# Cross attentions with 16 heads of 8: the value matmuls of a half batch issued in two parts each, at other places among scores, row units and output projection

## The chip, the cores and the metric

The kernel runs on one core of a Trainium2 chip. The time is device microseconds of that core for one execution of the whole program: four decoder layers of self attention, cross attention and a mixture of experts, in float32. Engines are named as the profile names them: PE is TensorE's matmuls, PEld its weight loads, DVE the vector engine, ACT the scalar engine, POOL GpSimd, SP SyncE.

## The reference, cut to what matters

The activations x are 16 x 256 x 128, the context 16 x 64 x 128. Of the twelve sublayers two are changed, the cross attentions of layers 0 and 2. Both have 16 heads of 8. The one of layer 0 (its q, k, v and output weights have a low-rank part that is folded into them first):

```python
att = jnp.einsum('bhtd,bhsd->bhts', q, k) * (1.0 / np.sqrt(D))      # D = 8
mask = jnp.tril(jnp.ones((T, S), bool))                             # T = 256, S = 64
att = jnp.where(mask, att, -jnp.inf)
att = jax.nn.softmax(att, axis=-1)
y = jnp.einsum('bhts,bhsd->bhtd', att, v)
y = y.transpose(0, 2, 1, 3).reshape(Bsz, T, C)
return lora_linear(y, Wp, bp, Ap, Bp)
```

The one of layer 2 has no mask, multiplies q and k by tables of positions, and takes part only for the 64 rows of each batch with the highest router score; the kernel computes all 256 rows and multiplies the output by the score where the rank is under 64, and by zero elsewhere:

```python
top_w, top_idx = jax.lax.top_k(rw, C)                               # C = 64
...
scores = jnp.einsum('bhcd,bhsd->bhcs', q, k) / jnp.sqrt(jnp.float32(d))
att = jnp.einsum('bhcs,bhsd->bhcd', jax.nn.softmax(scores, axis=-1), v)
...
out = jnp.zeros_like(query_seq).at[jnp.arange(B)[:, None], top_idx].set(src)
```

## The kernel before, in words

Both sublayers are built by `cross_attention_small` (L1697) from the class `Cross` (L1448). Each engine has its instructions in an order written out by hand, and engines wait for each other only by semaphores. A list of phases runs through the 16 batches as a pipeline without a hardware loop: in one phase `ph.norm` is three batches ahead, `ph.tokens` two, `ph.rows` one, `ph.quads` is the current one and `ph.late` the one before. So one phase does for five different batches, on TensorE: transposes of the normalised tokens (L254), the query projection (L1528), four "row units" (L1557), scores in two steps (L1608, L1612, L1617), values in two steps (L1645), the transposes of the attention output (L1666), the output projection (L1678) and the transposes of the maxima (L1589). A step s of 0 or 1 holds 8 of the 16 heads; "half a batch" in this text is one such step.

- A row unit u (`pe_unit`, L1557, and the mask matmul L1560 for u of 0 and 1 in layer 0) computes scores with queries on partitions, for half of the rows (t = u // 2) and half of the heads (gp = u % 2). The vector engine takes the maxima from it (L1569). Its matmuls read 32 rows of the array each: units 0 and 2 use row groups 0 and 1, units 1 and 3 row groups 2 and 3. After unit 3 the vector engine negates the maxima and splits them in two bf16 parts (`dve_pair`, L1577 to L1580), and TensorE transposes these (`pe_max`, L1589).
- Scores of step s (`pe_scores`) are computed anew with keys on partitions, into `st_bank`: the maxima are added by a selecting matmul (L1608), the mask in layer 0 (L1612), then the products (L1617). They too read 32 rows each: step 0 uses row groups 0 and 1, step 1 row groups 2 and 3. The scalar engine turns a whole step into probabilities with one exponential (L1626) into `probs_T`, of which there are two buffers.
- Values of step s (`pe_values`) are 8 matmuls: the weights are 128 columns of probabilities on 128 partitions, and 18 columns stream (two heads of 8 values and a one each). Together they count up `pv_done` once.
- Results other than scores and values go through two `work` banks that are opened in turn; a bank is opened when the reader of the one two openings earlier has signalled (`Order.open`).
- In layer 2 the vector engine has more to do in each phase: after unit 2 it normalises the tokens, ranks the router scores (L1859 to L1868), adds the weighted output to x (L1692) and only then takes the maxima of unit 3.

The order on TensorE is the part of `cross_attention_small` from L1752 on.

Of the kernel before, what the change touches and what calls it, by code (L numbers as in the profile page):

```python
# [14 lines left out]
P = 128  # L15
B, S, D, SC = 16, 256, 128, 64
H = 16
TILES = B * S // P
QT = S // P
# [228 lines left out]
def pe_turn_tokens(m, pe, order, name, tiles, norms):  # L248

    if norms:  # L250
        pe.wait_ge(m.sem.xn_ready, norms)
    bank = order.open(pe, name)
    for t in range(tiles):
        last = m.nc.tensor.transpose(bank[:, t * P:(t + 1) * P], m.xn[:, t, :], m.ident[:, :])  # L254
    last.then_inc(m.sem.work_full, 1)
# [53 lines left out]
class Heads:  # L309
# [181 lines left out]
    def pe_values(self, pe, k, bi, s):  # L491
        m, nc = self.m, self.m.nc
        n = k * self.steps + s
        pe.wait_ge(m.sem.exp_done, n + 1)
        if n >= 2:
            pe.wait_ge(m.sem.o_free, n - 1)
        for i in range(0, self.step, 2 if self.paired else 1):
            h = s * self.step + i
            for t in range(QT):
                if self.paired:  # L500
                    b, c = self.regions[i // 2][0:2]
                    at = (t * self.step + i) * (self.hd + 1)
                    last = nc.tensor.matmul(m.o_banks[n % 2][:, at:at + 2 * (self.hd + 1)],
                                            self.PT[:, n % 2, b, c + t * P:c + (t + 1) * P],
                                            self.V[:, bi, h // 2].rearrange("p a e -> p (a e)"), start=True, stop=True)
                    continue
                parts = [(b, c + t * P - q0, j) for b, c, ii, j, q0, nq in self.regions
                         if ii == i and q0 <= t * P < q0 + nq]
                if self.causal and len(self.keys) == 2 and t == 0:
                    parts = [x for x in parts if x[2] == 0]  # L510
                at = (t * self.step + i) * (self.hd + 1)
                for x, (b, c, j) in enumerate(parts):
                    mk = self.keys[j]
                    last = nc.tensor.matmul(m.o_banks[n % 2][:, at:at + self.hd + 1],
                                            self.PT[0:mk, n % 2, b, c:c + P],
                                            self.V[0:mk, bi, j, self.kvh(h), :],
                                            start=(x == 0), stop=(x == len(parts) - 1))
        last.then_inc(m.sem.pv_done, 1)
# [929 lines left out]
class Cross:  # L1448
# [178 lines left out]
                               m.st_bank[:, :, :].rearrange("p b c -> p (b c)"), ACT.Exp, scale=self.scale  # L1627
                               ).then_inc(m.sem.exp_done, 1)

    def pe_values(self, pe, order, ph, s):  # L1630
        m, nc = self.m, self.m.nc
        k = ph.quads.n
        n, e = k * self.STEPS + s, self.HD + 1
        pe.wait_ge(m.sem.exp_done, n + 1)
        if s == 0 and k >= 2:
            pe.wait_ge(m.sem.o_free, k - 1)
        if n == 0:
            order.copied(pe, ("v", 0))
            order.copied(pe, ("v", 1))
        for a in range(2):  # L1640
            for i in range(2):
                p = 2 * (2 * s + a) + i
                for t in range(QT):
                    at = (t * H + 2 * p) * e
                    last = nc.tensor.matmul(m.o_banks[ph.quads.bi][:, at:at + 2 * e],  # L1645
                                            self.PT[:, n % 2, a, i * S + t * P:i * S + (t + 1) * P],
                                            self.V[:, k, p, :, :].rearrange("p a e -> p (a e)"), start=True, stop=True)
        last.then_inc(m.sem.pv_done, 1)

# [45 lines left out]
def cross_attention_small(m, held, low=None, table=None, router=False):  # L1697


    nc, sem = m.nc, m.sem  # L1700
    with ExitStack() as ctx:
# [3 lines left out]
        heads = Cross(m, sb, causal=low is not None)  # L1705
# [14 lines left out]
        def emit(phases):  # L1720
            order = Order(m)
            with nc.Block() as block:
                @block.tensor
                def _(pe):
                    def start():
                        held.wait(pe)
                        if low is not None:
                            bank = order.open(pe, "low")
                            for n, k in enumerate((0, 1, 1, 2)):
                                last = nc.tensor.matmul(bank[:, n * P:(n + 1) * P], held["a"][:, k, :], held["bT"][:, n, :],  # L1730
                                                        start=True, stop=True)
                            last.then_inc(sem.work_full, 1)
                            order.copied(pe, "low")
                        heads.pe_keys(pe, order, w)
                        if low is not None:
                            pe.wait_ge(sem.ctx_ready, 1)
                            bank = order.open(pe, "bias")
                            nc.tensor.matmul(bank[:, 0:P], wide_bv[:, :], w.o, start=True, stop=False)
                            nc.tensor.matmul(bank[:, 0:P], m.ones[0:1, 0:P], held["bo"][:, :], start=False, stop=True
                                             ).then_inc(sem.work_full, 1)  # L1740

                    def route(ph):
                        if ph.tokens.n == 0:
                            pe.wait_ge(sem.ctx_ready, 1)
                        bank = order.open(pe, ("router", ph.tokens.n))
                        nc.tensor.matmul(bank[:, 0:S], rwide[:, :], m.xT[:, 0:S], start=True, stop=True).then_inc(sem.work_full, 1)

                    start()
                    for ph in phases:
                        if ph.tokens:  # L1750
                            pe_turn_tokens(m, pe, order, ("xT", ph.tokens.n), QT, ph.norms_before)
                        if ph.rows:  # L1752
                            heads.pe_unit(pe, order, ph, 0)
                        if ph.tokens:
                            heads.pe_query(pe, order, ph, w)
                        if ph.quads:
                            heads.pe_scores(pe, order, ph, 0)
                        if ph.tokens and router:
                            route(ph)
                        if ph.late:  # L1760
                            heads.pe_turn_out(pe, order, ph)
                        if ph.rows:
                            heads.pe_unit(pe, order, ph, 1)
                        if ph.quads:
                            heads.pe_scores(pe, order, ph, 1)
                        if ph.rows:
                            heads.pe_unit(pe, order, ph, 2)
                        if ph.quads:
                            heads.pe_values(pe, order, ph, 0)
                        if ph.late:  # L1770
                            heads.pe_out(pe, order, ph, w)
                        if ph.rows:
                            heads.pe_unit(pe, order, ph, 3)
                        if ph.quads:
                            heads.pe_values(pe, order, ph, 1)
                        if ph.rows:
                            heads.pe_max(pe, order, ph)

# [1895 lines left out]
```

## Time and profile before

| | us |
|---|---|
| median of 3 runs | 6287.87 |
| lowest, highest | 6282.65, 6297.63 |
| the profiled execution | 6319.67 |
| its span, first to last instruction | 6317.9 |
| TensorE busy in the span | 5678.6 (90%) |
| vector engine busy | 2966.9 (47%) |
| scalar engine busy | 2225.4 (35%) |

The profile is one execution of the whole program. Busy shares are averages over twelve sublayers with different limits, so the changed ones have to be read by themselves: layer 0's cross attention fills about 575 to 895 us of the span with full phases, layer 2's about 4366 to 4660 us. PEclk is the share of full speed that TensorE's clock was granted. In a timeline a row merges neighbouring instructions of one line; each f32 matmul appears as two instructions, and each has a weight load of its own, so the 8 value matmuls of a step are a row "x16".

### The profile page before, as it was taken

What the parts mean: (1) busy time and instruction counts of PE and PEld (TensorE: products, weight loads), DVE (VectorE), ACT (ScalarE), POOL (GpSimd) and SP (SyncE); (2) the same over time, 40 slices, a digit from 0 to 9 for tenths busy, and PEclk for the clock granted to TensorE, in tenths of its full rate; (3) what the DMA queues carried; (4) which work ended last, traced back from release to release, by engine and by line L of the source; (5) the groups of instructions that cost most, each with busy time, mean ns of one, the idle gap of its engine ahead of it and who ended that gap; (6) DMA issues with size and microseconds to landing.
All of it is one profiled execution on the core that took longest, in us unless ns stands there. A gap on an engine that the chain in (4) does not pass through costs nothing. (4 is left out here: it accounts for less than half of the span.)

```text
span 6317.9 us, 74273 instructions
## 1 busy us (share of the span) xinstructions
PE 5678.6 (90%) x28194; PEld 3155.5 (50%) x28194; DVE 2966.9 (47%) x6274; ACT 2225.4 (35%) x3920; POOL 995.2 (16%) x1422
## 2 busy tenths in 40 slices
PE   6999989999799799999997978888989967997999
PEld 2445654444354455555553335555754435884443
DVE  4663323332566455545544545555545533444443
ACT  1332114444233354444442434442123312332443
POOL 1221000000122133333330014441000000000000
PEclk8996559999799899999998989997569977998999
DMA  2000000000000000000000000000000010000000
GB/s 71 1 0 1 1 1 0 1 0 0 17 1 0 1 1 1 1 1 1 1 1 15 1 33 1 1 1 1 1 1 0 0 44 0 0 0 1 1 0 14
DMA packets 9846, 34.16 MB, mean 5 GB/s; under 512 B 1196, under 2 KB 6828, under 8 KB 8516
## 3 DMA queue, kind: packets, MB, share of 16 engines
q1 hardware_dynamic: 8784, 28.17, 1.2%
q8 instruction: 205, 3.36, 0.2%
q10 hardware_dynamic: 756, 1.80, 0.1%
q14 instruction: 101, 0.83, 0.0%
HBM read 27.87 MB, written 2.10 MB: 5 GB/s over the span
## 5 line engine op out<-in xcount | busy, mean ns | idle before, releaser
L2899 PE MATMUL expert_sum<-hidden,L_ffn_weights 128*128 128x512 f32 (+1 forms) x1600 | 857.0, 619 | 0.0
L3054 DVE TENSOR_TENSOR hidden<-hidden,weight_wide 128x512 f32<-128x512 f32 (+1 forms) x736 | 508.1, 691 | 709.8 <-ACT hidden L2979 701.3
L2979 ACT ACTIVATE hidden<-hidden_up,L_ffn_weights 128x512 f32<-128x512 f32 x576 | 395.8, 687 | 633.6 <-PE hidden_up L2880 633.5
L2880 PE MATMUL hidden_up<-tokens_T,L_ffn_weights 128*128 128x512 f32 x1152 | 600.1, 604 | 0.0
L2899 PEld LDWEIGHTS expert_sum<-hidden,L_ffn_weights 128*128 128x128 f32 (+1 forms) x1600 | 282.3, 192 | 309.4 <-issue 276.9
L2880 PEld LDWEIGHTS hidden_up<-tokens_T,L_ffn_weights 128*128 128x128 f32 x1152 | 221.9, 194 | 274.3 <-issue 246.7
L2102 ACT ACTIVATE probs_T<-scores_T 128x1024 f32<-128x1024 f32 (+1 forms) x256 | 235.8, 921 | 314.8 <-PE scores_T L2090 313.9
L805 ACT ACTIVATE probs_T<-scores_T 128x1536 f32<-128x1536 f32 x128 | 185.7, 1450 | 428.5 <-PE scores_T L787 428.5
L737 DVE TENSOR_REDUCE negmax<-work 128x4 f32<-128x1024 f32 (+1 forms) x192 | 233.5, 1219 | 173.7 <-PE work L728 173.7
L3046 DVE TENSOR_TENSOR hidden<-hidden_up,gate 128x512 f32<-128x512 f32 (+1 forms) x224 | 154.5, 690 | 310.8 <-ACT gate L2974 310.4
L787 PE MATMUL scores_T<-Q_slots,QK_T 32*128 32x512 f32 x768 | 297.8, 657 | 0.0
L2142 PE MATMUL values<-probs_T,V 128*64 128x256 f32 (+1 forms) x2048 | 251.5, 366 | 50.9 <-ACT attn_out_T L2171 49.2
L2090 PE MATMUL scores_T<-QT,KT 64*128 64x256 f32 (+1 forms) x2048 | 258.7, 373 | 29.4 <-PEq L128 13.5
L2974 ACT ACTIVATE gate<-hidden_up 128x512 f32<-128x512 f32 (+1 forms) x224 | 133.7, 597 | 423.1 <-PE hidden_up L2877 423.0
L724 PE MATMUL work<-K_slots,QK_T 32*128 32x512 f32 x768 | 275.8, 710 | 7.3 <-DVE negmax L737 7.3
L2124 POOL TENSOR_TENSOR probs_added<-probs_T 128x512 f32<-128x512 f32 x128 | 168.6, 1317 | 701.3 <-ACT probs_T L2102 671.2
L2041 DVE TENSOR_REDUCE negmax<-work 128x2 f32<-128x640 f32 x256 | 199.0, 819 | 126.6 <-PE work L2012 126.6
L1645 PEld LDWEIGHTS values<-V,probs_T 128*128 128x128 f32 x1024 | 223.3, 330 | 40.3 <-issue 40.3
L2090 PEld LDWEIGHTS scores_T<-QT,KT 64*128 64x128 f32 x2048 | 193.1, 193 | 93.7 <-issue 59.5
L2876 PE MATMUL hidden_up<-tokens_T,L_ffn_weights 128*128 128x512 f32 (+1 forms) x448 | 234.0, 604 | 0.6 <-DVE hidden L3046 0.6
L2877 PE MATMUL hidden_up<-tokens_T,L_ffn_weights 128*128 128x512 f32 (+1 forms) x448 | 232.2, 600 | 0.0
L243 POOL TENSOR_SCALAR rstd<-mean_var 128x2 f32<-128x2 f32 (+1 forms) x136 | 31.2, 229 | 1275.7 <-DVE mean_var L228 801.9
(445 smaller groups left out, 10070.9 us busy)
## 6 DMA issues: line engine op xcount, KB each, us to landing
L_ffn_weights<-L_ffn_weights_dram SPq DMA_DIRECT2D x1, 5244.0 KB, 17.2
L_ffn_weights<-L_ffn_weights_dram SPq DMA_DIRECT2D x1, 4184.0 KB, 18.0
L_ffn_weights<-L_ffn_weights_dram SPq DMA_DIRECT2D x1, 3108.0 KB, 14.5
L_ffn_weights<-L_ffn_weights_dram SPq DMA_DIRECT2D x1, 2276.0 KB, 9.3
L_xattn_weights<-L_xattn_weights_dram SPq DMA_DIRECT2D x1, 2124.0 KB, 8.6
L_xattn_weights<-L_xattn_weights_dram SPq DMA_DIRECT2D x1, 2115.0 KB, 7.7
out_dram<-X SPq DMA_DIRECT2D x1, 2048.0 KB, 8.7
L_attn_weights<-L_attn_weights_dram SPq DMA_DIRECT2D x1, 1184.5 KB, 5.2
```

What stands on the lines that cost most here:

```text
L724: nc.tensor.matmul(bank[:, a * 512:(a + 1) * 512], self.QK[g, bi, 0, t * P:(t + 1) * P], self.Ks[g, j0:j0 + nj, 0:nk], start=True, stop=False)
L737: nc.vector.tensor_reduce(own, bank[:, :].rearrange("p (a j k) -> p a j k", a=2, k=nk), AX.X, ALU.max).then_inc(order.free(("rows", fi, u) ...
L787: return nc.tensor.matmul(m.st_bank[:, bank, :], self.QK[self.group(g), bi, 1, q0:q0 + P], self.Qs[self.group(g), bi, j:j + nj, q0:S], sta ...
L2090: last = nc.tensor.matmul(m.st_bank[:, a, c:c + nq], self.kt(bi, p, a, k0, P), self.QT[self.half(a), bi, p, q0:q0 + nq], start=not self.ct ...
L2102: nc.scalar.activation(self.PT[:, n % 3, :, 0:cols], m.st_bank[:, :, 0:cols], ACT.Exp, scale=self.scale).then_inc(m.sem.exp_done, 1)
L2142: last = nc.tensor.matmul(m.o_bank[self.half(a), q0:q0 + nq], self.V[:, bi, x, h * self.HD:(h + 1) * self.HD], self.PT[:, n % 3, a, c:c + ...
L2876: nc.tensor.matmul(m.up_banks[2 * (j % 2)][0:x.rows, :], x.gate, mine, start=True, stop=True)
L2877: nc.tensor.matmul(m.up_banks[2 * (j % 2) + 1][0:x.rows, :], x.up, mine, start=True, stop=True).then_inc(sem.hidden_full, 1)
L2880: nc.tensor.matmul(m.up_banks[j % 4][0:x.rows, :], x.up, mine, start=True, stop=True).then_inc(sem.hidden_full, 1)
L2899: nc.tensor.matmul(m.y_banks[g % 2][:, :], x.down, hidden[0:x.rows, j % RING, :], start=c == 0 and down_bias is None, stop=c == N - 1).the ...
L2979: nc.scalar.activation(hidden[0:x.rows, j % RING, :], m.up_banks[j % 4][0:x.rows, :], x.act, bias=0.0 if x.bias is None else x.bias).then_ ...
L3054: nc.vector.tensor_tensor(own, own, wide[0:x.rows, n % 3, :], ALU.mult).then_inc(sem.scaled, 1)
```

## The change

`pe_values` gets a further argument `a` and issues only the 4 matmuls of one half of the step. The waits stand before the first half (a = 0), the signal behind the second (a = 1), so that `pv_done` counts as before. The four parts of a phase are placed anew: (0,0) before scores of step 1, (0,1) behind them, (1,0) behind the output projection and before unit 3, (1,1) behind unit 3. Nothing else is altered; no other engine's order changes.

```diff
-    def pe_values(self, pe, order, ph, s):
+    def pe_values(self, pe, order, ph, s, a):
         m, nc = self.m, self.m.nc
         k = ph.quads.n
         n, e = k * self.STEPS + s, self.HD + 1
-        pe.wait_ge(m.sem.exp_done, n + 1)
-        if s == 0 and k >= 2:
+        if a == 0:
+            pe.wait_ge(m.sem.exp_done, n + 1)
+        if s == 0 and a == 0 and k >= 2:
             pe.wait_ge(m.sem.o_free, k - 1)
-        if n == 0:
+        if n == 0 and a == 0:
             order.copied(pe, ("v", 0))
             order.copied(pe, ("v", 1))
-        for a in range(2):
-            for i in range(2):
...
+        for i in range(2):
...
-        last.then_inc(m.sem.pv_done, 1)
+        if a == 1:
+            last.then_inc(m.sem.pv_done, 1)
...
                         if ph.rows:
                             heads.pe_unit(pe, order, ph, 1)
                         if ph.quads:
+                            heads.pe_values(pe, order, ph, 0, 0)
                             heads.pe_scores(pe, order, ph, 1)
+                            heads.pe_values(pe, order, ph, 0, 1)
                         if ph.rows:
                             heads.pe_unit(pe, order, ph, 2)
-                        if ph.quads:
-                            heads.pe_values(pe, order, ph, 0)
                         if ph.late:
                             heads.pe_out(pe, order, ph, w)
+                        if ph.quads:
+                            heads.pe_values(pe, order, ph, 1, 0)
                         if ph.rows:
                             heads.pe_unit(pe, order, ph, 3)
                         if ph.quads:
-                            heads.pe_values(pe, order, ph, 1)
+                            heads.pe_values(pe, order, ph, 1, 1)
                         if ph.rows:
                             heads.pe_max(pe, order, ph)
```

TensorE in a phase of layer 0, from unit 1 to the transposes of the maxima, before (L1557 with L1560 is unit 1, the next L1557 unit 2, the last one unit 3; L1678 the output projection):

```order
818 L1557 MATMUL work<-K_slots,QT 128x256 x2
819 L1560 MATMUL work<-mask_rows,identb 128x256 x2
820 L1608 MATMUL scores_T<-negmax_T,sel_pair 128x256 x4
821 L1612 MATMUL scores_T<-mask_pair,identb 128x2x128 x2
822 L1617 MATMUL scores_T<-QT,K_slots 128x256 x4
823 L1557 MATMUL work<-K_slots,QT 128x256 x2
824 L1645 MATMUL values<-V,probs_T 128x18 x8
825 L1678 MATMUL work<-L_xattn_weights,attn_out_T 128x128 x2
826 L1557 MATMUL work<-K_slots,QT 128x256 x2
827 L1645 MATMUL values<-V,probs_T 128x18 x8
828 L1589 MATMUL work<-identb,negmax_pair 128x128 x2
```

and the same stretch now:

```order
822 L1557 MATMUL work<-K_slots,QT 128x256 x2
823 L1560 MATMUL work<-mask_rows,identb 128x256 x2
824 L1645 MATMUL values<-V,probs_T 128x18 x4
825 L1608 MATMUL scores_T<-negmax_T,sel_pair 128x256 x4
826 L1612 MATMUL scores_T<-mask_pair,identb 128x2x128 x2
827 L1617 MATMUL scores_T<-QT,K_slots 128x256 x4
828 L1645 MATMUL values<-V,probs_T 128x18 x4
829 L1557 MATMUL work<-K_slots,QT 128x256 x2
830 L1679 MATMUL work<-L_xattn_weights,attn_out_T 128x128 x2
831 L1645 MATMUL values<-V,probs_T 128x18 x4
832 L1557 MATMUL work<-K_slots,QT 128x256 x2
833 L1645 MATMUL values<-V,probs_T 128x18 x4
```

Two runs of 8 have become four of 4; scores of step 1 and unit 2, neighbours before, now have a value part between them, and only 4 value matmuls stand between unit 3 and the transposes of the maxima.

TensorE in a phase of layer 2, where there is no mask, before:

```order
5108 L1557 MATMUL work<-K_slots,QT 128x256 x2
5109 L1608 MATMUL scores_T<-negmax_T,sel_pair 128x256 x4
5110 L1617 MATMUL scores_T<-QT,K_slots 128x256 x4
5111 L1557 MATMUL work<-K_slots,QT 128x256 x2
5112 L1645 MATMUL values<-V,probs_T 128x18 x8
5113 L1678 MATMUL work<-L_xattn_weights,attn_out_T 128x128 x2
```

and now:

```order
5147 L1557 MATMUL work<-K_slots,QT 128x256 x2
5148 L1645 MATMUL values<-V,probs_T 128x18 x4
5149 L1608 MATMUL scores_T<-negmax_T,sel_pair 128x256 x4
5150 L1617 MATMUL scores_T<-QT,K_slots 128x256 x4
5151 L1645 MATMUL values<-V,probs_T 128x18 x4
5152 L1557 MATMUL work<-K_slots,QT 128x256 x2
5153 L1679 MATMUL work<-L_xattn_weights,attn_out_T 128x128 x2
```

Here unit 1, the scores and unit 2 stood in one row without a matmul on the full array between them; now there is a value part on either side of the scores.

## Rows read from the trace of the kernel before

**Rows 1.** The page: an engine's busy time, its share of the span, instructions.
```profile
PE 5678.6 (90%) x28194; PEld 3155.5 (50%) x28194; DVE 2966.9 (47%) x6274; ACT 2225.4 (35%) x3920; POOL 995.2 (16%) x1422
```
**Rows 2.** Busy time by stretch: layer 0's full phases, then layer 2's.
```profile
core 0: us, PE busy (x) PEld busy (x) DVE busy (x) ACT busy (x) POOL busy (x), PEclk, DMA share, GB/s
575.00:895.00 320.00, 317.89 (x1405) 208.69 (x1404) 90.99 (x269) 47.92 (x74) 21.47 (x39) 0.50 0.00 1
4366.00:4660.00 294.00, 292.03 (x1308) 214.69 (x1308) 145.14 (x410) 47.62 (x74) 13.11 (x26) 0.50 0.00 1
```
**Rows 3.** Waits in 575 to 895 us: total us, times, longest.
```profile
PEld scores_T L1608 <- DVE negmax L1569: 8.5, 13, 0.7
```
**Rows 4.** Timeline of weight loads, layer 0: start, us, what, count, idle before.
```profile
640.86 0.13 PEld L1608 LDWEIGHTS scores_T<-negmax_T,sel_pair 32*128 32x128 bf16 x4 [0.41 <-issue]
...
641.94 0.29 PEld L1617 LDWEIGHTS scores_T<-QT,K_slots 32*128 32x128 f32 x2 [0.41 <-issue]
641.97 0.29 PEld L1557 LDWEIGHTS work<-K_slots,QT 32*128 32x128 f32 x2
...
643.95 3.49 PEld L1645 LDWEIGHTS values<-V,probs_T 128*128 128x128 f32 x16 [0.65 <-issue]
647.32 0.97 PEld L1678 LDWEIGHTS work<-L_xattn_weights,attn_out_T 128*128 128x128 f32 x4
648.51 0.50 PEld L1557 LDWEIGHTS work<-K_slots,QT 32*128 32x128 f32 x4 [0.23 <-issue]
649.67 3.49 PEld L1645 LDWEIGHTS values<-V,probs_T 128*128 128x128 f32 x16 [0.65 <-issue]
652.89 0.32 PEld L1589 LDWEIGHTS work<-identb,negmax_pair 128*128 128x128 bf16 x2
```
**Rows 5.** The same view, layer 0's first phase with values, no projection in it.
```profile
581.87 3.49 PEld L1645 LDWEIGHTS values<-V,probs_T 128*128 128x128 f32 x16 [0.65 <-issue]
585.40 0.51 PEld L1557 LDWEIGHTS work<-K_slots,QT 32*128 32x128 f32 x4
```
**Rows 6.** Timeline of all engines, a phase of layer 2, from unit 1 on.
```profile
4502.00 0.51 PEld L1557 LDWEIGHTS work<-K_slots,QT 32*128 32x128 f32 x4 [0.43 <-ACT router_rows L1810]
...
4503.02 0.63 PE L1608 MATMUL scores_T<-negmax_T,sel_pair 32*128 32x256 bf16 x4
...
4503.44 0.63 PE L1617 MATMUL scores_T<-QT,K_slots 32*128 32x256 f32 x2
...
4503.45 0.80 PE L1557 MATMUL work<-K_slots,QT 32*128 32x256 f32 x2
4503.87 0.63 PE L1617 MATMUL scores_T<-QT,K_slots 32*128 32x256 f32 x2
...
4505.28 0.29 PEld L1645 LDWEIGHTS values<-V,probs_T 128*128 128x128 f32 x1 [0.65 <-issue]
```
**Rows 7.** Timeline of ACT and DVE in the phase of rows 4.
```profile
644.07 1.02 ACT L1626 ACTIVATE probs_T<-scores_T 128x1024 f32<-128x1024 f32 x1 [4.11 <-PE scores_T L1617]
...
649.79 0.69 DVE L1569 TENSOR_REDUCE negmax<-work 128x8 f32<-128x512 f32 x1 [0.74 <-PE work L1557]
...
651.03 0.31 DVE L1580 COPY negmax_pair<-negmax_pair 128x96 bf16<-128x96 bf16 x2
```
**Rows 8.** Timeline of DVE in the phase of rows 6.
```profile
4505.53 0.69 DVE L1569 TENSOR_REDUCE negmax<-work 128x8 f32<-128x512 f32 x1
...
4509.19 0.16 DVE L1868 SCALAR_TENSOR_TENSOR router_score<-rank,router_score 128x2 f32<-128x2 f32 x1
4510.03 0.61 DVE L1692 SCALAR_TENSOR_TENSOR X<-work,router_score,X 128x128 f32<-128x128 f32 x2 [0.67 <-PE work L1678]
```
**Rows 9.** Busy time by stretch, as rows 2: layer 0's keys, what follows, a phase's beginning.
```profile
554.30:557.50 3.20, 3.20 (x56) 2.99 (x52) 0.00 (x0) 1.45 (x3) 0.00 (x0) 1.00 0.02 8
557.60:561.00 3.40, 1.58 (x7) 0.77 (x6) 1.57 (x8) 1.78 (x4) 1.76 (x3) 1.00 0.00 0
...
589.80:593.20 3.40, 3.35 (x14) 1.80 (x14) 1.54 (x4) 0.38 (x1) 0.00 (x0) 0.50 0.00 0
```

More of the change, by code:

```diff
@@ L1633, in pe_values @@
         n, e = k * self.STEPS + s, self.HD + 1
-        pe.wait_ge(m.sem.exp_done, n + 1)
-        if s == 0 and k >= 2:
+        if a == 0:
+            pe.wait_ge(m.sem.exp_done, n + 1)
+        if s == 0 and a == 0 and k >= 2:
             pe.wait_ge(m.sem.o_free, k - 1)
-        if n == 0:
+        if n == 0 and a == 0:
             order.copied(pe, ("v", 0))
             order.copied(pe, ("v", 1))
-        for a in range(2):
-            for i in range(2):
[L1642 to L1647, printed above, removed]
-        last.then_inc(m.sem.pv_done, 1)
+        for i in range(2):
+            p = 2 * (2 * s + a) + i
+            for t in range(QT):
+                at = (t * H + 2 * p) * e
+                last = nc.tensor.matmul(m.o_banks[ph.quads.bi][:, at:at + 2 * e],
+                                        self.PT[:, n % 2, a, i * S + t * P:i * S + (t + 1) * P],
+                                        self.V[:, k, p, :, :].rearrange("p a e -> p (a e)"), start=True, stop=True)
+        if a == 1:
+            last.then_inc(m.sem.pv_done, 1)
     def dve_values(self, dve, link, ph):
```

## The prediction

> **What bounds the kernel now.** I first looked up where the changed lines run. They belong to two of twelve layers, the cross attentions of layers 0 and 2, which take about 320 and 294 us of the 6317.9 us span. The table by stretch [rows 2] says the same of both: TensorE is busy 317.9 of 320 us and 292.0 of 294, the vector engine 91 and 145, the scalar engine 48 each. So TensorE is the bound, and it runs at half rate: the granted clock reads 0.50, which is 1.2 GHz of 2.4, in both, while the page gives TensorE 90% of the whole span [rows 1]. The waits inside the stages are small: the largest that holds up weight loads and names another engine is 8.5 us in 13 pieces [rows 3]. There is therefore next to nothing on TensorE that a new order could fill. What counts is how many microseconds the same matmuls need in the new order, and whether the clock changes.
>
> Next I read one phase of layer 0 in the timeline of weight loads [rows 4]. Each f32 matmul appears as two instructions, so 8 value matmuls are the "x16" rows. From the start of one group to the start of the next:
> - 16 value instructions to the output projection: 643.95 to 647.32, 3.37 us, 0.21 us each. This is the pace of loading 128 columns of probabilities; the 18 columns that stream take no time beside it.
> - output projection to row unit 3: 1.20. Row unit 3 to the second value run: 1.15. That run to the maxima's transposes: 3.22.
> - scores of step 1, from their first load at 640.86 to the first value load at 643.95: 3.09. In this stretch lies **row unit 2 as well**: its loads start at 641.97, 0.03 us after those of the scores. The scores use rows 64 to 127 of the array (groups 2 and 3), unit 2 rows 0 to 63 (groups 0 and 1), and the two run at once. Unit 2 costs nothing today. Layer 2 shows it too: unit 2's matmuls start at 4503.45, within the scores [rows 6].
>
> **The change part by part.** Per phase TensorE still does 32 value instructions, two scores, four row units and one projection; nothing is added but order.
>
> *Unit 2 alone.* The value part (0,1) now stands between scores 1 and unit 2. Value matmuls take all 128 rows, so unit 2 can't start beside the scores any more. It will stand between two full-array groups, as unit 3 does today: +1.15 us [rows 4]. Bounds: 0.86 (the bare streaming of its two instructions per row group, at the step of 0.43 us from 4503.44 to 4503.87 [rows 6]) and 1.20.
>
> *Value runs in pieces.* A run pays at its ends where it meets a group of 32-row matmuls. 16 instructions between two such groups take 3.53 us (581.87 to 585.40 [rows 5]) against 3.37 where the next group is a full-array one, whose weights are loaded ahead. Eight fewer at 0.21 give 1.82 for a part with row-group work on both sides. A part behind a full-array group has its first load hidden: half of 3.37, 1.69. A part before the maxima: 3.22 - 1.71 = 1.51. Layer 0: part (0,0) stands behind unit 1's mask matmul, 1.69; (0,1) 1.82; (1,0) behind the projection, 1.69; (1,1) 1.51. Sum 6.71 against 3.37 + 3.22 = 6.59 now: +0.12. In layer 2 there is no mask; unit 1 flows into the scores now, 1.02 us from 4502.00 to 4503.02 [rows 6], and will need unit 3's 1.15 and then a part of 1.82: 1.95 + 1.82 + 1.69 + 1.51 = 6.97, +0.38. The projection comes after unit 2 instead of after values: its load is no longer ahead, but its seam with the next group is; I leave it at 1.20 (bounds 1.15 and 1.35).
>
> The row and a rule differ here. The rows show a value run's loads 0.21 us apart though each matmul is recorded longer than that, so a load for all rows does run beside a matmul on all rows. The Trainium skill (TensorE: Matmul & The Clock Gate, "The mechanism" of packing small matmuls) says weight loads overlap running matmuls only when the row group differs. By that rule no value load would be hidden inside a run, cutting a run would cost nothing, and the +0.12 and +0.38 would go, which takes 7.5 us off the sum. The trace does not agree with it.
>
> *The wait before the maxima.* The transposes of the negated maxima wait for the vector engine, which works on them from unit 3 on. Today the 3.22 us of values cover that. Layer 0: from unit 3's load (648.51) to the end of the last copy (651.03 + 0.31) is 2.83 us [rows 4, 7]; TensorE will now be there after 1.15 + 1.51 = 2.66. A new wait of 0.17. Layer 2 is worse, since the vector engine does unit 2's maxima, the normalising, the router's ranks, the residual and then unit 3 strictly in order, and unit 2 now comes late. From unit 2's load: 1.28 to its reduction (as for unit 3 in layer 0, 648.51 to 649.79), 3.82 to the end of the ranks (4505.53 to 4509.19 + 0.16), 0.61 for the residual, 1.55 for unit 3's reduction and the pair (as 649.79 to 651.34 in layer 0) [rows 4, 7, 8]: 7.26 and small gaps, 7.3. TensorE: unit 2 1.15, projection 1.20, part 1.69, unit 3 1.15, part 1.51: 6.70. A new wait of 0.6. Behind it on TensorE's queue stand the next phase's token transposes and unit 0. Bounds: none, and 1.5 if the vector engine is held up once more.
>
> *Waits that move.* Part (0,0) waits for the first exponential; scores 1 waited for the same one in the same place, so this is free. Part (1,0) waits for the second: it starts at 644.07, 0.12 us after the first load behind the scores, and takes 1.02 [rows 7], and TensorE has part (0,1), unit 2 and the projection before it, over 4 us. Free. The values' bank and the probabilities' buffers are given back earlier, which nobody waits for.
>
> *Sum.* Layer 0: 1.15 + 0.12 + 0.17 = 1.44 us; layer 2: 1.15 + 0.38 + 0.6 = 2.13. Of the 16 phases with scores 15 have units and scores together (in the last there is no unit to be overlapped, and the cuts cancel). 15 x (1.44 + 2.13) = 54 us. On the profiled execution: 6319.7 + 54 = 6373. That execution is 0.5% above the median of the runs, 6287.9, on which 54 us make **6341 us**, 0.85% slower.
>
> **The rivals.**
>
> *The clock rises in these stages: faster.* The granted clock went from 0.50 to 1.00 where TensorE had just had keys and values as matmuls on many rows and columns without a pause (554.3 to 557.5: 56 of them), and fell after a stretch with TensorE busy 1.58 of 3.40 us [rows 9]. Long runs of 18-column matmuls are the emptiest thing in these stages, and the change spreads them. Were the clock at 1.00 in both, TensorE's 610 us would halve, and the vector engine's chain (145 us of 294 in layer 2) would keep some of it: some 200 us less, **about 6090**. Against it: the fullest stretch of a phase, from the maxima's transposes to unit 1 (589.8 to 593.2 is inside it), is the same in both orders, and its repetitions never raised the clock in 614 us [rows 2, 9]. The change only thins what lies outside it, unit 2 beside the scores above all. And each stage enters at 0.50. It decides if shorter empty stretches alone let the clock rise. The Trainium skill (TensorE: Matmul & The Clock Gate, "Why this matters for your kernels") asks only that TensorE be kept busy without gaps for the full rate; by that both stages should run at it already, and the trace speaks against that.
>
> *Unit 2's loss is made up: no change.* If the overlap with the scores was worth less than unit 2's stand-alone time, because both share something, and the vector engine's covers hold, only the seams are left: 15 x 0.5 = 8 us, **6296**. Against it: the scores step by 0.43 us with unit 2's matmuls running beside them [rows 6], and four such steps and a seam make up the stretch to the value load; unit 2 adds nothing to it.
>
> *The vector engine's chain sets layer 2: slower still.* If ranks and maxima make TensorE wait 1.5 us in each of 15 phases, and the projection costs 0.15 more in both layers: 54 + 13.5 + 4.5 = 72, **6360**. For it: the vector engine is busy half of layer 2 [rows 2].
>
> *Only the bare overlap is lost*: 0.85 a phase, seams and waits hidden: 26 us, **6314**.
>
> **How the numbers follow.** Forecast 0.65, with its own spread of 6325 to 6355; chain 0.13, bare overlap 0.09, no change 0.06, clock 0.07. A measurement of this kernel can tell about 0.2% (12.6 us) from no change. The clock and the no-change cases are the 0.13 left out of the range or at its edge; the range goes from 6308, under the bare overlap, to 6368, above the chain. Faster: the clock, 0.07. Same: 0.06. Slower: 0.87.
>
> **What would show it.** In the changed profile: granted clock 0.50 in both layers; unit 2's load about 1.8 us after the first value load behind the scores, alone, and 1.15 before the projection's; "x8" rows of value loads, four a phase; the maxima's transposes (L1589) idle before on the negmax pair, 0.1 to 0.2 us in layer 0 and about 0.6 in layer 2; both stages longer, by about 22 and 32 us. A granted clock above 0.50 in steady phases, or unit 2 starting beside any score matmul, would make the prediction wrong.

## The result, and the profile after

The changed kernel takes 6352.92 us (median of 7 runs, 6323.94 to 6363.57) against 6295.64 (7 runs, 6282.65 to 6323.03): a ratio of 1.008, 95% interval 1.0053 to 1.0108. It is slower by 57 us where 54 were forecast; the interval stands for 33 to 68 us.

The span of the profiled execution grew by only 24 us, 6317.9 to 6341.9, so the two spans must not be subtracted. The changed stages have to be read by themselves. The same view as [rows 2], each stage from its first value matmul to its last, for the kernel before and then the changed one:

```profile
581.90:898.80 316.90, 315.38 (x1390) 209.53 (x1388) 90.09 (x265) 46.81 (x72) 20.54 (x37) 0.50 0.00 1
4369.60:4662.20 292.60, 290.63 (x1300) 214.76 (x1298) 143.23 (x404) 46.91 (x72) 12.67 (x25) 0.50 0.00 1
```
```profile
572.70:906.90 334.20, 332.67 (x1406) 221.34 (x1406) 90.16 (x270) 46.85 (x72) 21.55 (x39) 0.50 0.00 1
4364.20:4687.50 323.30, 315.19 (x1315) 223.22 (x1314) 144.02 (x410) 46.95 (x72) 13.15 (x26) 0.50 0.00 1
```

By these rows layer 0 grew by 17.3 us and layer 2 by 30.7, 48 together. About 5 of the 48 come from where the count starts: the first value part now stands ahead of the scores of step 1, so the rows of the changed kernel hold 16 and 15 more matmuls (the count behind the busy time). Counted from the first load of the selecting matmul (L1608) to the last load of the output projection, with 1432 and 1338 matmuls in both kernels, the stages take 327.3 and 302.3 us before and 341.5 and 330.9 now: **14.2 and 28.6 more, 43 together**. TensorE's busy time grew by the same 14.2 in layer 0 and by 22.5 in layer 2; the remaining 6.1 of layer 2 are waiting. The granted clock is 0.50 in all four rows. What the rows above leave of the span, 5708.4 and 5684.4 us, is nearly all code that the change doesn't touch; over the eleven profiled executions of this study it lies between 5656 and 5710 us. That is the scatter of one execution, and 24 us are well inside it.

One phase of layer 0 in the changed kernel, weight loads, the view of [rows 4]:

```profile
637.43 0.13 PEld L1560 LDWEIGHTS work<-mask_rows,identb 128*128 128x128 bf16 x2 [0.65 <-issue]
637.62 1.83 PEld L1645 LDWEIGHTS values<-V,probs_T 128*128 128x128 f32 x8
639.49 0.13 PEld L1608 LDWEIGHTS scores_T<-negmax_T,sel_pair 32*128 32x128 bf16 x4
...
640.57 1.36 PEld L1617 LDWEIGHTS scores_T<-QT,K_slots 32*128 32x128 f32 x8 [0.41 <-issue]
642.58 1.78 PEld L1645 LDWEIGHTS values<-V,probs_T 128*128 128x128 f32 x8 [0.65 <-issue]
644.40 0.50 PEld L1557 LDWEIGHTS work<-K_slots,QT 32*128 32x128 f32 x4
645.55 0.93 PEld L1679 LDWEIGHTS work<-L_xattn_weights,attn_out_T 128*128 128x128 f32 x4 [0.65 <-issue]
646.36 1.83 PEld L1645 LDWEIGHTS values<-V,probs_T 128*128 128x128 f32 x8
648.23 0.51 PEld L1557 LDWEIGHTS work<-K_slots,QT 32*128 32x128 f32 x4
649.38 1.78 PEld L1645 LDWEIGHTS values<-V,probs_T 128*128 128x128 f32 x8 [0.65 <-issue]
651.10 0.13 PEld L1589 LDWEIGHTS work<-identb,negmax_pair 128*128 128x128 bf16 x2
```

The scores take 2.01 us from 640.57 to 642.58, exactly what they took in [rows 4] with unit 2 beside them (641.94 to 643.95). Unit 2 now stands alone from 644.40 to the projection's load at 645.55 and costs 1.15. Nothing waits before the maxima's transposes at 651.10. In layer 2 something does; the same view, and the vector engine in the same phase:

```profile
4500.37 1.83 PEld L1645 LDWEIGHTS values<-V,probs_T 128*128 128x128 f32 x8
4502.24 0.51 PEld L1557 LDWEIGHTS work<-K_slots,QT 32*128 32x128 f32 x4
4503.39 1.78 PEld L1645 LDWEIGHTS values<-V,probs_T 128*128 128x128 f32 x8 [0.65 <-issue]
4505.73 0.13 PEld L1589 LDWEIGHTS work<-identb,negmax_pair 128*128 128x128 bf16 x2 [0.56 <-DVE negmax_pair L1580]
```
```profile
4503.41 0.16 DVE L1871 SCALAR_TENSOR_TENSOR router_score<-rank,router_score 128x2 f32<-128x2 f32 x1
4503.60 0.61 DVE L1693 SCALAR_TENSOR_TENSOR X<-work,router_score,X 128x128 f32<-128x128 f32 x2
4504.13 0.68 DVE L1569 TENSOR_REDUCE negmax<-work 128x8 f32<-128x512 f32 x1
...
4505.36 0.31 DVE L1580 COPY negmax_pair<-negmax_pair 128x96 bf16<-128x96 bf16 x2
```

The vector engine goes from the ranks to the residual to unit 3's maxima without a pause, and TensorE waits 0.56 us for it: the chain that the prediction described. (The row counts from the end of the last value load. By the steps of 0.21 us between value loads the transposes could have been loaded at 4505.11 instead of 4505.73, so the phase loses 0.6.)

### The profile page after: what moved, and what is told of

Same layout as the page of the kernel before. It is cut to its first block and busy times, and to the rows that moved or that the text cites. A ratio compares the mean times of both kernels' runs of the same rounds, so it can differ in the third digit from the quotient of the medians.

```text
span 6341.9 us, 74273 instructions
## 1 busy us (share of the span) xinstructions
PE 5693.6 (90%) x28194; PEld 3165.9 (50%) x28194; DVE 2967.1 (47%) x6274; ACT 2226.7 (35%) x3920; POOL 997.8 (16%) x1422
## 5 line engine op out<-in xcount | busy, mean ns | idle before, releaser
L2093 PE MATMUL scores_T<-QT,KT 64*128 64x256 f32 (+1 forms) x2048 | 256.4, 370 | 29.5 <-PEq L128 13.5
L1569 DVE TENSOR_REDUCE negmax<-work 128x8 f32<-128x512 f32 x128 | 88.4, 690 | 382.3 <-PE work L1557 283.5
L1645 PE MATMUL values<-V,probs_T 128*128 128x18 f32 x1024 | 234.8, 375 | 1.6 <-ACT probs_T L1626 1.6
L2879 PE MATMUL hidden_up<-tokens_T,L_ffn_weights 128*128 128x512 f32 (+1 forms) x448 | 234.5, 605 | 0.7 <-DVE hidden L3049 0.7
```

What stands on the lines that cost most here:

```text
L2093: last = nc.tensor.matmul(m.st_bank[:, a, c:c + nq], self.kt(bi, p, a, k0, P), self.QT[self.half(a), bi, p, q0:q0 + nq], start=not self.ct ...
L2879: nc.tensor.matmul(m.up_banks[2 * (j % 2)][0:x.rows, :], x.gate, mine, start=True, stop=True)
```

## The experiments

Theory A is the prediction's: what costs is unit 2's lost place beside the scores, then the wait in layer 2, with small seams. Theory B puts the loss on the cutting of the value runs. Theory C is the clock: shorter empty stretches would keep it up. The measure is the phase, from one set of maxima's transposes to the next; at a granted clock of 0.50 twelve or thirteen of them in a row agree within 0.02 us, while times of whole runs scatter by tens of us. All phases in one table, with the median time beside that of the kernel before on the same chip:

| kernel | layer 0 | layer 2 | us, kernel before |
|---|---|---|---|
| before | 21.04 | 19.53 | |
| changed | 21.95 | 21.47 | 6352.9, 6295.6 |
| unit 2 back beside the scores | 20.69 | 19.59 | 6294.9, 6292.4 |
| only step 1's values cut | 20.87 | 19.36 | 6298.1, 6292.4 |
| before, unit 2 moved only | 22.31 | 21.24 | 6352.6, 6292.9 |
| changed, ranks late | 21.95 | 20.86 | 6356.8 (one execution), 6292.9 |
| unit 1 beside scores 0 | 19.75 | 18.25 | 6230.3, 6292.9 |
| and unit 3 behind unit 2 | 19.32 | 17.81 | 6244.9, 6292.9 |
| units 1 and 3 beside scores 0 | 18.87 | 17.85 | 6180.9, 6297.0 |

**Unit 2 put back.** In the changed kernel:

```diff
                             heads.pe_scores(pe, order, ph, 1)
-                            heads.pe_values(pe, order, ph, 0, 1)
                         if ph.rows:
                             heads.pe_unit(pe, order, ph, 2)
+                        if ph.quads:
+                            heads.pe_values(pe, order, ph, 0, 1)
```

> The changed kernel with one step put back: value part (0,1) stands behind row unit 2 instead of before it, so unit 2 is next to the scores of step 1 again. Theory A (the loss is unit 2's lost overlap): unit 2's loads start within 0.1 us of the scores' in both layers, and a phase is 1.15 us shorter in layer 0 than the changed kernel's 21.95 us, and some 0.16 more since part (0,1) now ends at the projection: 20.6 to 20.8, below the 21.04 of the kernel before. Layer 2: 21.47 less 1.3 less the wait of 0.56 before the maxima, as unit 2's maxima and the ranks come earlier: 19.5 to 19.7. Time about the kernel before's, 6290 to 6300. Theory B (the loss is the cutting itself, four runs instead of two): a phase stays at 21.7 or more in layer 0 and 21.2 in layer 2, and the time at 6340 or more.

Measured: 20.69 and 19.59 us a phase, both in theory A's ranges; ratio to the kernel before 0.9995 (0.9973 to 1.0016). Its layer 0, weight loads:

```profile
641.02 0.29 PEld L1617 LDWEIGHTS scores_T<-QT,K_slots 32*128 32x128 f32 x2 [0.41 <-issue]
641.05 0.29 PEld L1557 LDWEIGHTS work<-K_slots,QT 32*128 32x128 f32 x2
...
643.03 1.78 PEld L1645 LDWEIGHTS values<-V,probs_T 128*128 128x128 f32 x8 [0.65 <-issue]
644.69 0.97 PEld L1679 LDWEIGHTS work<-L_xattn_weights,attn_out_T 128*128 128x128 f32 x4
```

Unit 2 starts 0.03 us after the scores again, inside the same 2.01 us. All four value parts are still there; layer 0 is even 0.35 us a phase below the kernel before, and layer 2 is 0.06 above it. Theory B falls: the cuts don't cost what the change lost.

**Only step 1's values cut.** The order before, except `pe_values(1, 0)` behind the projection and `pe_values(1, 1)` behind unit 3.

> The kernel before with only the values of step 1 cut: part (1,0) behind the output projection, unit 3, part (1,1); the values of step 0 stand in one run behind unit 2 as before. Theory A (a run behind a full-array group starts with its loads hidden, seams are small): layer 0's phase about 0.2 us under the 21.04 of the kernel before, layer 2's 19.4 to 19.7 (0.2 less, and up to 0.3 of a wait before the maxima, since only 1.7 us of values cover it); time 6285 to 6297. Theory B (each cut costs): a phase longer by 0.3 us or more in both layers, 6305 or more.

Measured: 20.87 and 19.36, each 0.17 under the kernel before, ratio 0.9995 (0.9973 to 1.0016). The gain of 15 x 0.34 = 5 us can't be seen in whole runs: the median, 6298.1, is even 1 us above the range. By the phases a value part behind the projection is a small gain.

**Unit 2 moved alone.** In the kernel before, with whole value runs:

```diff
                             heads.pe_scores(pe, order, ph, 1)
-                        if ph.rows:
-                            heads.pe_unit(pe, order, ph, 2)
                         if ph.quads:
                             heads.pe_values(pe, order, ph, 0)
+                        if ph.rows:
+                            heads.pe_unit(pe, order, ph, 2)
```

> The kernel before, values uncut, with one step moved: row unit 2 stands behind the values of step 0 instead of behind the scores of step 1. Theory A (unit 2 beside the scores is free, alone it costs 1.15 us): a phase longer by 1.15 for unit 2 and 0.16 for a value run that now ends at 32-row matmuls, 1.2 to 1.3 in all: 22.3 us in layer 0 (21.04 before), 20.8 in layer 2 (19.53 before), perhaps some tenths more in layer 2 if the ranks come too late; time +37 to +45 us. Theory B (cutting the value runs costs, unit 2's place doesn't): phases within 0.2 us of the kernel before, time within 6 us.

Measured: 22.31 in layer 0, 1.27 above the kernel before; 21.24 in layer 2, 0.4 above the 20.8, and the wait that makes up the difference stands in its row:

```profile
4442.67 0.13 PEld L1589 LDWEIGHTS work<-identb,negmax_pair 128*128 128x128 bf16 x2 [0.37 <-DVE negmax_pair L1580]
```

Time 6352.6, ratio 1.0089 (1.0055 to 1.0122). This one step, with nothing cut, makes the kernel as slow as the change did: 2.98 us in the two phases together, against 2.85. The time is 60 us over the kernel before, above the 37 to 45 that were expected; 15 x 2.98 = 45 is what the phases give, and the interval, 35 to 77 us, holds both.

**Ranks behind the maxima.** The changed kernel, `ranks(ph)` on the vector engine moved from ahead of `dve_out` to behind `dve_max`; TensorE's order untouched.

> The changed kernel with the vector engine's ranks of layer 2 put behind the negated maxima of unit 3 and their copy; TensorE's order is untouched. If the wait before the transposes of the maxima comes from the vector engine's chain of unit 2, normalising, ranks, residual and unit 3: the wait of 0.56 us goes, layer 2's phase falls from 21.47 to 20.8 to 20.95 us, layer 0's stays at 21.95. If something else sets it, layer 2's phase stays.

Measured: 20.86 in layer 2, 0.61 less, and 21.95 in layer 0. The wait was the vector engine's chain; with the ranks moved it is gone. This kernel was executed once, in 6356.8 us, so only its phases are used.

**The clock, pushed once.** Both orders, with 36 extra matmuls in the third batch of each layer:

```diff
+                        if ph.quads and ph.quads.n == 2:
+                            pe.wait_ge(sem.exp_done, ph.quads.n * heads.STEPS)
+                            for c in range(36):
+                                nc.tensor.matmul(m.st_bank[:, c % 2, 0:256], m.identb[:, :], m.onesb[:, 0:256],
+                                                 start=True, stop=True)
                         if ph.quads:
                             heads.pe_scores(pe, order, ph, 0)
```

> The changed kernel with 36 extra bf16 matmuls of 128 rows, 128 weight columns and 256 streamed columns, once in each of the two layers, before the scores of step 0 of the third batch. They write into the scores' bank, which the scores then overwrite. They test whether the stage can run at the full clock once it is there. Theory A (nothing in a phase holds the clock up in either order): granted clock 1.00 for some us around the burst, then 0.50 again within one or two phases; time within 10 us of the changed kernel's. Theory C (the emptier stretches are what brings the clock down, and the new order has shorter ones): the clock stays at 1.00 for many phases with this order, a phase of layer 0 falls from 21.95 to 11 to 14 us, and the time falls by 50 to 250 us; with the old order it doesn't.

> The kernel before with the same 36 extra matmuls in the same place. Theory A: granted clock 1.00 around the burst, then 0.50 again within one or two phases; time within 10 us of the kernel before. Theory C: the same here, while the new order keeps the full clock. If this order keeps it as well, the order doesn't matter to the clock and both layers merely never reached it.

Measured, layer 0, busy time by stretch (columns as in rows 2), the changed order and then the old one:

```profile
616.00:626.00 10.00, 10.00 (x83) 7.23 (x83) 1.33 (x5) 2.31 (x3) 0.93 (x2) 1.00 0.00 0
626.00:629.00 3.00, 3.00 (x16) 2.46 (x12) 1.57 (x4) 0.00 (x0) 0.72 (x1) 0.51 0.00 0
640.00:680.00 40.00, 39.90 (x173) 26.77 (x170) 12.56 (x38) 5.06 (x9) 3.31 (x6) 0.50 0.00 0
```
```profile
592.00:602.00 10.00, 10.00 (x85) 6.82 (x83) 3.05 (x9) 2.31 (x3) 1.66 (x3) 1.00 0.00 0
602.00:605.00 3.00, 3.00 (x16) 3.00 (x17) 1.38 (x5) 0.00 (x0) 0.00 (x0) 0.55 0.00 0
605.00:640.00 35.00, 34.91 (x156) 21.25 (x155) 10.87 (x32) 6.33 (x10) 3.15 (x6) 0.50 0.00 1
```

The clock went to 1.00, stayed there for some 10 us, and was at 0.50 again in the same phase, with both orders; every later phase of layer 0 had the old length. TensorE never stopped meanwhile: it is busy 10.00 of 10.00 us before the clock falls and 3.00 of 3.00 behind. Layer 2 shows the same, with 7 us at 1.00 in the changed order and 10 in the old one. Theory C falls: the new order keeps the clock up no longer than the old one. Each kernel was executed once: 6363.5 and 6295.4 us, 11 above the changed kernel's median and 3 above the old one's, both within the scatter of their kernels.

**Unit 1 beside the scores of step 0.** If theory A holds, the same overlap can be had a second time. Unit 1 uses row groups 2 and 3, the scores of step 0 groups 0 and 1. From the order with step 1's values cut:

```diff
                         if ph.quads:
                             heads.pe_scores(pe, order, ph, 0)
+                        if ph.rows:
+                            heads.pe_unit(pe, order, ph, 1)
                         if ph.tokens and router:
                             route(ph)
                         if ph.late:
                             heads.pe_turn_out(pe, order, ph)
-                        if ph.rows:
-                            heads.pe_unit(pe, order, ph, 1)
```

> The order with only the values of step 1 cut (20.87 and 19.36 us a phase), and row unit 1 moved from behind the attention output's transposes to directly behind the scores of step 0. Unit 1 reads row groups 2 and 3, these scores 0 and 1. Theory A (32-row matmuls of other row groups run beside the scores for nothing): unit 1's loads start within 0.1 us of the scores', and a phase falls by 0.9 to 1.15 us in both layers, less up to 0.3 where scores of step 1 then wait for the first exponential: 19.7 to 20.1 in layer 0 and 18.2 to 18.6 in layer 2; time 6255 to 6275. If the overlap needs something that only step 1 has, the phases stay within 0.1 us of 20.87 and 19.36.

Measured: 19.75 and 18.25 us at a clock of 0.50, as forecast, and 6230.3 us, ratio 0.990 (0.9868 to 0.9932). That is 25 us under the range, and something else came with the overlap. Its layer 0, three neighbouring phases by stretch, and weight loads at the beginning of the middle one:

```profile
632.50:652.20 19.70, 19.49 (x96) 13.36 (x100) 6.34 (x19) 3.21 (x5) 1.66 (x3) 0.50 0.00 1
652.20:667.20 15.00, 14.36 (x96) 9.63 (x100) 6.34 (x19) 3.17 (x5) 1.66 (x3) 0.73 0.01 2
667.20:687.00 19.80, 19.59 (x96) 13.46 (x100) 6.34 (x19) 3.21 (x5) 1.66 (x3) 0.50 0.00 0
```
```profile
651.99 0.29 PEld L1617 LDWEIGHTS scores_T<-QT,K_slots 32*128 32x128 f32 x2 [0.41 <-issue]
652.02 0.29 PEld L1557 LDWEIGHTS work<-K_slots,QT 32*128 32x128 f32 x2
...
653.63 0.11 PEld L1560 LDWEIGHTS work<-mask_rows,identb 128*128 128x128 bf16 x2 [0.33 <-issue]
```

The middle phase has the same 96 matmuls and takes 15.0 us instead of 19.7. The granted clock rose within it, while the scores of step 0 and unit 1 ran side by side: it reads 0.50 from 650.0 to 653.1, with TensorE busy 3.10 of 3.10 us, and 1.00 from 653.3 to 660.0. It was at 0.50 again from 660.2 on. It happened in 2 of 14 phases of layer 0 and 3 of layer 2, and in no steady phase of the kernels above, the pushed ones aside. In the profiled execution these five phases are 18 us shorter than their neighbours, most of the 25.

**Unit 3 directly behind unit 2 as well**, and the values of step 1 whole behind the projection.

> As the kernel with unit 1 beside the scores of step 0, and unit 3 moved to directly behind unit 2, so that no 32-row matmul stands between value runs; values of step 0, output projection, values of step 1. Unit 3 reads the scores' row groups 2 and 3, so it can't run beside them but needs no seam: its 1.15 us become 0.85, and one seam of 0.16 goes; and the maxima are ready long before they are wanted. A phase 0.3 to 0.5 us below the kernel with unit 1 beside the scores of step 0: 19.3 to 19.7 in layer 0, 17.8 to 18.2 in layer 2; time 5 to 15 us lower. Against it: unit 3's bank is freed only after the vector engine's ranks and residual in layer 2, and the projection waits for unit 2's bank; if that binds, layer 2 gains nothing or loses.

Measured: 19.32 and 17.81 us a phase, both in the ranges, so putting unit 3 there, and with it leaving the values of step 1 uncut, is worth 0.43 and 0.44. The time, 6244.9 (0.9928, 0.9906 to 0.9951), isn't below the last kernel's: in its profile one phase of layer 0 and three of layer 2 saw the full clock, and how many do differs from run to run.

**Units 1 and 3 beside the scores of step 0.** TensorE's order is now transposes, unit 0, query, scores 0, unit 3, unit 1, router, transposes of the output, scores 1, unit 2, values 0, projection, values 1, maxima. The vector engine takes unit 3's maxima ahead of unit 1's:

```diff
                             heads.dve_slots(dve, order, ph)
                         if ph.rows:
+                            heads.dve_unit(dve, order, ph, 3)
                             heads.dve_unit(dve, order, ph, 1)
...
                         if ph.rows:
-                            heads.dve_unit(dve, order, ph, 3)
                             heads.dve_pair(dve, link, order, ph)
```

> The kernel with units 1 and 3 moved, taken one step on: unit 3 stands directly behind the scores of step 0, ahead of unit 1, and the vector engine takes its maxima before unit 1's (the values of step 0 are one run behind unit 2, the values of step 1 one run behind the projection). The scores of step 0 stream for 1.7 us on row groups 0 and 1, units 3 and 1 together 1.7 us on groups 2 and 3. Theory A: both units are free beside the scores, and a phase loses the 0.85 us that unit 3 still cost: 18.4 to 18.7 us in layer 0 and 16.9 to 17.3 in layer 2 where the clock is at 0.50 (19.32 and 17.81 with unit 3 behind unit 2); more phases than before see a granted clock of 1.00, since less time passes with few matmuls at work. Time 6200 to 6225. Against it: unit 3 waits for unit 0's bank and unit 1 for the query's, which the vector and scalar engines give back late; a wait of 0.5 us or more at either would leave the phases at 19.3 and 17.8.

Measured: 6180.89 us, ratio 0.981 (0.9774 to 0.9847): the best of the study, below the range. Phases at 0.50 are 18.87 and 17.85 us, 0.2 and 0.6 above the ranges. Against the kernel with unit 3 behind unit 2 layer 0 gained 0.45 of the 0.85, and layer 2 nothing (17.81 there): the banks take it back, as the case against it said. In layer 0 the transposes of the attention output wait for the vector engine to free unit 3's bank, 6.8 us in 14 phases, where the kernel with unit 3 behind unit 2 has no such wait. In layer 2 it is the router's matmul that waits for this bank:

```profile
4403.62 0.50 PEld L1747 LDWEIGHTS work<-xT,router_wide 128*128 128x128 f32 x2 [1.40 <-DVE negmax L1569]
```

But 10 of 14 phases of layer 0 saw the full clock for about half of their time: the first took 12.6 us, the nine others 13.5 to 13.9. In layer 2 four did for a shorter part and took 15.7 to 15.8. Its two stages, from the first value matmul to the last:

```profile
577.40:808.10 230.70, 222.01 (x1386) 151.31 (x1384) 87.22 (x264) 48.40 (x72) 20.97 (x38) 0.66 0.00 1
4252.10:4511.00 258.90, 245.50 (x1296) 189.38 (x1294) 141.27 (x402) 47.06 (x72) 11.15 (x24) 0.53 0.00 1
```

Layer 0 went from 316.9 us to 230.7 with the same matmuls in another order (1390 and 1386 of them in the two rows), at a mean granted clock of 0.66 for 0.50. Of the 116 us that this kernel gains on the one before, 15 x (2.17 + 1.68) = 58 are what its phases at 0.50 give; most of the rest goes with the raised clock.

## Why the prediction was right

The sign, the place and the two main causes were right, and the time came out near: 57 us measured, 54 forecast. The phases show that the terms were 11 us too dear in sum. Point by point:

- **Unit 2 alone, 1.15 us.** Measured 1.15 (644.40 to 645.55). It is the largest term; putting the unit back takes the loss away, and moving it alone makes the kernel before as slow as the change. It carries 15 x 2 x 1.15 = 34 us.
- **The wait before the maxima.** Layer 2: 0.6 forecast, 0.56 in the row and 0.61 in the phase, and it goes when the ranks are moved. Layer 0: 0.17 forecast, none measured. I had counted to the start of the load row. The transposes used to be loaded ahead of their turn (the row of 0.32 us at 652.89 in rows 4, 0.13 us at 651.10 now), so the load could come later without loss. It was close: the vector engine's copy ends at 651.05.
- **Value parts.** Layer 0's (0,0): 1.69 forecast, 1.52 measured (0.54 us from the mask's loads to the selecting matmuls' before, 640.32, in the row below, to 640.86 in rows 4; 2.06 now, 637.43 to 639.49). I had left out that the mask's seam with 32-row work goes when the part takes its place. Part (0,1): 1.82, measured 1.82. Projection with part (1,0): 2.89 forecast, 2.68 measured (645.55 to 648.23), since the value loads now start during the projection's (646.36, before 645.55 + 0.93). These two are 0.17 and 0.21 too dear in the sum; with the missing wait they bring layer 0 from the forecast 1.44 to the measured 0.91 a phase. Layer 2 measures 1.94 against 2.13, and the projection's 0.21 is the difference.

```profile
640.32 0.13 PEld L1560 LDWEIGHTS work<-mask_rows,identb 128*128 128x128 bf16 x2 [0.65 <-issue]
```

- **The sum.** 15 x (0.91 + 1.94) = 43 us, and the stages counted between the same instructions grew by 43 as well, 14 and 29 where 22 and 32 were forecast. Against the 54 of the sum that is 11 too few, and against the 57 of the medians 14; nothing here explains these 14, but the interval, 33 to 68 us, holds both numbers. So the nearness of 57 to 54 is partly luck.
- **The rule of the Trainium skill on weight loads** (TensorE: Matmul & The Clock Gate, "The mechanism" of packing small matmuls), by which cutting would cost nothing, came near in result: with unit 2 beside the scores the four parts made a phase 0.35 us shorter in layer 0 and 0.06 longer in layer 2. Its reason doesn't fit the trace: value loads follow each other every 0.21 us in all kernels, while each value matmul, on the same rows, is recorded with 0.24 to 0.40 us (the profile models a matmul's end). The same section also lets a load into a background weight buffer be pulled ahead of running matmuls, which fits; I had read it too narrowly.
- **The clock rival.** The value stretches were shortened and the clock stayed at 0.50 in every phase of the changed kernel; when pushed, it fell back within the phase. My reading of rows 9 was wrong: the 56 matmuls from 554.3 on ran at 1.00 already. Ahead of the rise, from 550.5 to 554.0, TensorE had been busy 3.50 of 3.50 us with 14 matmuls; the stretch from 589.8 on has as many in 3.40 us, busy 3.35 of them, and no rise followed. Rises in steady phases came only in kernels that have more of what the change took away, 32-row groups side by side.
- **"Next to nothing that a new order could fill"** was wrong. TensorE's busy share of 99% hides that in units and scores, with 32 rows for each matmul and two row groups in use, half of the array stands idle. I had seen this for unit 2, and didn't ask whether units 1 and 3 could do the same; the kernel that does it is 116 us faster than the one before.

That the clock's rises come from the overlap is likely, but not shown. For it: they are there in the three kernels that have the overlap at both steps, and absent, outside the stages' beginnings and the pushes, in those that have it once or never. In layer 0 each of the 14 rises (2, 1 and 11) came while the scores of step 0 ran beside a unit, or within 0.8 us behind that. In layer 2, 8 of 10 came behind the scores of step 1 and unit 2, a pair that the kernel before has too, but there without the pair of step 0 some 4 us ahead of it. Against taking it as shown: the same moves also took units that stood alone out of the phase, and no run does one without the other.

## What to carry to other kernels

Before moving a matmul, look at which rows of the array its neighbours use: here two groups on different rows that were next to each other in the order ran at once, and a full-array group between them ended that, at 1.15 us for a unit. A busy share near 100% doesn't say that the order is exhausted; the start times of the weight loads do. And compare stages by their steady phase, or between the same instructions on both sides, not by the span of one execution or from an instruction that the change has moved.

## What the runs showed of the hardware

- Scores and units on different row groups start 0.03 us apart and together take what the scores take alone, 2.01 us with and without unit 2.
- A change between full-array and 32-row matmuls costs a seam: a run of 16 value instructions takes 3.53 us to the next unit's load (rows 5) and 3.37 to the projection's (rows 4), 0.16 less.
- With TensorE busy 99% of the time the granted clock stayed at 0.50 for over 300 us. 36 extra matmuls raised it for 7 to 10 us and no longer.
- In the kernels with both pairs side by side it rose without extra work, in some phases: mean 0.66 over layer 0 in the best kernel, 0.50 in the changed one.
